# Smaller node chunks for the last 13 node tiles, and two node stages to a place in the last 32 steps

**Profile.** How to read it: one execution, slowest core, us unless ns; L and a number is a source line. 1 busy time by engine, 2 the same in 40 slices (tenths; PEclk the granted TensorE clock), 3 DMA queues, 4 the chain that set the end, 5 groups by cost and what they waited for, 6 DMA issues and landing times.

```text
span 2129.2 us, 39131 instructions
## 1 busy us (share of the span) xinstructions
PE 1716.4 (81%) x14357; PEld 1341.9 (63%) x14357; DVE 1261.2 (59%) x1969; ACT 958.7 (45%) x2107; POOL 1555.7 (73%) x1642
## 2 busy tenths in 40 slices
PE   5578677878877778878878888999878988878776
PEld 4466566667666666767767767666666665655554
DVE  6667776776776676777676777342242332433456
ACT  2256565556555555655555556332222322222323
POOL 6777777777777777777777777777777777777750
PEclk9789999899989999999999999999999999989988
DMA  7546565556655656667756756767656656756765
GB/s 226 176 144 198 182 185 184 164 188 203 195 169 184 185 190 210 191 182 224 219 183 208 233 183 208 212 217 202 178 172 190 197 175 178 177 150 174 187 139 131
DMA packets 382053, 398.81 MB, mean 187 GB/s; under 512 B 176831, under 2 KB 316091, under 8 KB 381219
## 3 DMA queue, kind: packets, MB, share of 16 engines
q1 hardware_dynamic: 313186, 208.47, 33.6%
q0 software_dynamic: 52544, 108.57, 19.2%
q10 hardware_dynamic: 16128, 79.21, 9.6%
HBM read 306.54 MB, written 89.55 MB: 186 GB/s over the span
## 4 chain that ended last, share of the span: by engine, by line
POOL 51%; issue 19%; PE 15%; DVE 12%; DMA 2%; ACT 0%; DVEq 0%; SPq 0%; ACTq 0%; POOLq 0%
POOL xg L719 50%; DVE lr L1202 4%; PE psD L1587 4%; PE psM L1465 3%; PE psC L1522 3%; DVE lr L1200 2%; PE psT L1455 2%; PE psC L1587 1%; DMA xg<-x_plus_be,src_all 1%; DVE hot L1027 1%; DVE parts_r L1061 1%; DMA ea<-in_edge_attr 1%; POOL lr L751 1%; DMA out_rows<-lr 1%; PE psT L1477 1%
## 5 line engine op out<-in xcount | busy, mean ns | idle before, releaser
L719 POOL DMA_INDIRECT xg<-x_plus_be,src_all x1568 | 1491.2, 951 | 477.9 <-issue 474.9
L1465 PE MATMUL psM<-WeT,eaT 128*128 128x128 f32 x3232 | 485.7, 298 | 154.3 <-DVE xg L1182 150.3
L1465 PEld LDWEIGHTS psM<-WeT,eaT 128*128 128x128 f32 x3232 | 437.2, 209 | 192.4 <-issue 162.1
L1182 DVE TENSOR_TENSOR xg<-psM,xg 128x512 f32<-128x512 f32 x404 | 259.3, 683 | 360.1 <-DMA xg<-x_plus_be,src_all 358.7
L833 ACT CAST cb_r<-psC 128x392 f16<-128x392 f32 x784 | 356.3, 494 | 251.9 <-PE psC L1522 244.3
L1522 PE MATMUL psC<-lr 128*128 128x196 f16 x3136 | 363.6, 254 | 125.4 <-DVE lr L1202 122.9
L803 ACT COPY eaT<-psT 128x512 f32<-128x512 f32 x404 | 237.0, 587 | 334.5 <-PE psT L1455 329.2
L1522 PEld LDWEIGHTS psC<-lr 128*128 128x128 f16 x3136 | 273.2, 102 | 172.6 <-DVE lr L1202 161.6
L1202 DVE TENSOR_TENSOR lr<-psI,keyd 128x3136 f16<-128x3136 f16 x196 | 348.6, 1778 | 0.0
L814 ACT ACTIVATE xg<-xg 128x512 f32<-128x512 f32 x404 | 253.3, 635 | 157.5 <-DVE xg L1182 131.6
L1169 DVE TENSOR_TENSOR acc<-acc,psT 128x64 f32 x202 | 44.8, 222 | 434.3 <-PE psT L1486 430.1
(11 more groups left out here) (166 smaller groups left out, 837.9 us busy)
## 6 DMA issues: line engine op xcount, KB each, us to landing
ea<-in_edge_attr SPq DMA_DIRECT2D x202, 512.0 KB
counts<-cb_r ACTq DMA_DIRECT2D x98, 784.0 KB
pn<-counts SPq DMA_DIRECT2D x108, 512.0 KB
xg<-x_plus_be,src_all POOLq DMA_INDIRECT x1568
pn<-counts SPq DMA_DIRECT2D x72, 256.0 KB
pn<-in_x SPq DMA_DIRECT2D x2, 1536.0 KB, 15.5
x_plus_be<-pn SPq DMA_DIRECT2D x2, 1536.0 KB
out_rows<-lr SPq DMA_DIRECT2D x12, 256.0 KB, 2.8
```

The costliest lines, as they stand in the source:

```text
L719: pool.indirect_dma_start(rows_[:, j, :], None, table, bass.IndirectOffsetOnAxis(ap=index[:, j:j + 1], axis=0)).then_inc(signal, 16)
L1182: nc.vector.tensor_add(m, psM[h][:, :].rearrange("p (j d) -> p j d", j=JH), m).then_inc(s_pre, 1)
L1465: ins = nc.tensor.matmul(psM[h][:, j * D:(j + 1) * D], eaT[h][:, j, :], WeT[:, :], start=True, stop=True)
```

**Timings so far.**

| | us |
|---|---|
| median of three runs | 2131.54 (2131.40 to 2132.12) |
| the profiled execution: its time | 2130.89 |
| the profiled execution: span of the trace | 2129.2 |
| TensorE matmul busy | 1716.4 (81%) |
| GpSimd busy | 1555.7 (73%) |
| VectorE busy | 1261.2 (59%) |
| ScalarE busy | 958.7 (45%) |

**Computes.**

```python
def layer0(x, src, dst, edge_attr):
    msg = relu(x[src] + edge_attr @ We.T + be)
    aggr = segment_sum(msg, dst, N)
    h = ((1 + eps) * x + aggr) @ W1.T + b1
    h = relu((h - bn_rm) * rsqrt(bn_rv + 1e-5) * bn_g + bn_b) @ W2.T + b2
    h = (h - mean(h)) * rsqrt(var(h) + 1e-5) * ln_g + ln_b
    return relu(h + x)

def layer1(x, src, dst):
    return segment_sum(x[src] @ W, dst, N) + x @ W_self

x = layernorm(x + layer0(x, src, dst, edge_attr))
x = layernorm(x + layer1(x, src, dst))
```

**Modification.** The sizes of the last chunks, in tiles, go from five of 2 and three of 1 to three of 2 and seven of 1, so there are 19 chunks in place of 17. A place in a step takes two node stages from step 170 on, before from step 186 on.

```diff
-        sizes = [4] * 9 + [2] * 5 + [1] * 3
+        sizes = [4] * 9 + [2] * 3 + [1] * 7
...
     def ticks(self, g):
-        return 2 if g >= self.G - 16 else 1
+        return 2 if g >= self.G - 32 else 1
```

**Outcome.** New time over old: 0.9981, so close to no change.

The changed kernel takes 2127.98 us (median of 20 runs, 2121.51 to 2130.87) against 2131.51 us for the kernel before, run beside it (20 runs, 2127.43 to 2136.04). The ratio is 0.9981, 95% interval 0.9974 to 0.9988: faster by 0.19%, or 4.0 us, with 2.6 to 5.5 us as bounds. The profiled execution took 2124.82 us, 3 us under the median, and its span is 2123.1 us (before 2129.2). Of these 6.1 us, 1.8 us are there already at the last gather and are no part of the change: the gathers of the two traces stand 1.5 to 1.7 us apart already in steps 157 to 169, ahead of any changed work.

A forecast was written before the change was run, and what follows sets the result against it. The prediction took GpSimd's gathers to bound the kernel from step 170 on. Its terms, -1.9 us for the wait, +0.4 for memsets and about +0.5 for pieces, summed to -1.0 us: 2130.5 us, range 2125 to 2138.

The forecast's parts named there:

- GpSimd's gathers set the loop, and their end stays: From step 170 on, gathers of 1.25 us each, eight per 10 us step, hold the kernel; the last gather's time stays.
- The stretch behind the gathers keeps its length: After the last gather, about 70 us keep their length in the main, as tiles 46, 47, 48 keep sizes and steps.
- About 2 us less of TensorE work per step ahead of the end, mostly hidden: Dense work just ahead of the end: tile 45 alone is left, 3 x 0.64 us less per step, mostly under the gathers.
- The wait for a piece of counts: The wait ending at 2063.73 us, at most 1.9 us behind the gathers' data, may shrink; entered as -1.9 us.
- Two more memsets, 0.4 us, and 26 more pieces, 0.5 us: Costs against the gain: two threshold memsets at 0.19 us each, and 26 more pieces to load in smaller packets, about 0.5 us.
- The strongest way to slower: TensorE falls behind the gathers: One-tile chunk pairs need six pieces a step from a ring of four; 1.9 us waits over four steps give 2139 us.
- the sign: Whole kernel: faster, by a sum of -1.0 us; chance of faster by over 0.2% 0.24, within 0.2% 0.50, slower 0.26.

**Why the prediction was right in its direction, and which step failed.**

The change is faster by 0.19%, interval 0.12 to 0.26%. The main cause: it takes the dense products of tiles 42 to 46 (the products with edge counts that make up the second layer's sum) earlier, so that fewer of them are left when the last tile's chain of node stages runs, and that chain decides the end. The kernel before with its own chunks and pace, but with dense runs of a single chunk allowed two steps earlier, took 2126.21 us, ratio 0.9983 (0.9974 to 0.9992): the same gain without the change. The part that is pinned down in the traces is 1.8 us: the edges end with step 201 and the loop with step 205, and at the top of step 204 VectorE adds three finished dense runs into `acc` in the midst of the last tile's stages before, and one small one after. The stretch from that tile's first VectorE stage to the first product behind the loop was 11.56 us before and 9.77 us after; with the chunks of the change and tile 46 held back one step it was 11.56 us again.

Point by point.

- *GpSimd's gathers set the loop, and their end stays.* Held. They keep their pitch of 1.25 us, and even a kernel whose TensorE and VectorE were 15 us late (the new chunks at the old pace) issued its last gather at 2057.88 us, where it was 2057.75 us before. The gathers had buffers enough for that delay.
- *The stretch behind the gathers keeps its length, because the last three chunks (tiles 46, 47, 48) keep the steps of their node stages.* This is the step that failed. From the start of the last gather to the end it was 71.45 us and became 67.14 us. The steps of the node stages are indeed the same; what else is laid into these steps is not, and I never counted it. By the plan's rules ten dense runs are added in steps 202 to 205 before, and seven after. I followed where TensorE's blocks go, and left out that each run ends in an addition of 0.69 us on VectorE, the engine of the last chain.
- *About 2 us less of TensorE work per step ahead of the end, mostly hidden.* The prices were right: two-tile runs of 1.46 us, one-tile runs of 0.82 us. Up to the last gather it is hidden, as said.
- *The wait for a piece of counts (loaded from DRAM for a dense product) would shrink by 1.9 us.* It did not: it ends 5.98 us behind the start of the last gather before, 5.95 us after (1.89 and 1.54 us behind the start of the addition of the gathers' data, from which the 1.9 us were counted). The cause is the order in the DMA queue, which the change leaves alone: the load of the last tile's x waits for a VectorE stage of tile 47 (12.0 us before, 8.0 us after), and the pieces of step 201 stand behind it. With the pieces ahead of it the kernel before took 2127.03 us (ratio 0.9982) and the changed one 2124.45 us (0.9968). The Trainium skill, "DMA: Bandwidth & Descriptors", section "Anatomy of one DMA — SWDGE (gpsimd) path", says that a semaphore wait happens on the sequencer that issues a transfer, not on the DMA engine; the trace agrees, as the pieces were issued at 2060.51 us, right behind the x load at 2060.14 us.
- *Two more memsets, 0.4 us, and 26 more pieces, 0.5 us.* The memsets were 18 in 3.24 us for 16 in 2.98 us, 0.26 us more. No run times the 26 pieces alone; they show as 6.2 us of TensorE waits between 1850 and 2060 us, where the trace before lists none, and the gathers hide them.
- *The strongest way to slower: TensorE falls behind the gathers.* Not with the change as a whole, but with half of it: the chunks alone, at the old pace, took 2145.72 us (1.0069). The addition of the last gather's data then started 19.44 us behind that gather's start, and 4.09 us before. The pace alone took 2134.10 us (1.0013). Each half is slower, the two together are faster: the small chunks need the pace, or tiles 42 to 45 run back to back and TensorE, as the traces suggest, waits at their stages; and the pace alone leaves more dense work to the end (five dense runs to add in steps 204 and 205, where there were four).

So the sum was -1.0 us and the measured difference -4.0 us: the sign came out by luck and not for the reason given, as the -1.9 us for the wait did not come and the 1.8 us of the additions were not in the sum.

What stays open is the rest, some 2 us, ahead of the last tile's first stage: from the start of the last gather to it, 16.70 us before and 14.05 us after. It goes with dense work too, for the kernel before with single chunks two steps earlier has 12.92 us there. That the pieces held behind the load of x make the difference was tried and did not come out in the traces: without the hold the two kernels are 14.42 and 9.98 us, still 4.4 us apart; their times, with ratios whose intervals overlap, do not decide it. In the traces of the kernel before and the changed one most of the 2.65 us can be placed. 0.8 us is one dense block: before, all three of step 201 run behind the wait for the held pieces, in the changed kernel two. 1.5 us are TensorE's clock: the last edge group's segments (the products that sum its messages) take 1.98 us at the half clock before and 1.09 us at the full one after, and the dense block behind them 1.46 and 0.82 us. The Trainium skill, "TensorE: Matmul & The Clock Gate", section "Part 1: The HAM clock gate", says that the half clock is the default and activity releases it; these two traces agree, as TensorE idled 5.97 us ahead of this stretch before and 3.00 and 1.98 us, with a dense block between, after. But there is one trace for each kernel, and the one with tile 46 held back had the half clock there too (1.98 us) with nearly the idle times of the changed kernel (3.01 and 2.55 us); so that the change brings the full clock there is argued and not shown.

**What to carry to other kernels.**

A plan that keeps a chain's own steps can still shorten it: count what else each engine of the last chain has to do in these steps, the small follow-up operations too (here 0.69 us for each finished run), and move that work ahead of the point where the hidden stretch ends. Two settings that were changed together are timed apart as well: here one alone cost 14.7 us, the other 2.8 us, and both together gained 4.0 us. In a queue that issues in order, a transfer that waits for a late stage belongs behind those that the next step needs (here 3.8 us in the kernel before).

**What the runs showed of the hardware.**

Pieces in smaller packets cost the queue little time. The changed kernel moves 407621 packets in place of 382053, with nearly the same bytes (398.82 and 398.81 MB), and the time that the packets of its main queue took rose from 33.6% to 34.5% of the 16 engines' span. From the DMA issues of the changed kernel's page (count, size, median us from issue to landing):

```profile
pn<-counts SPq DMA_DIRECT2D x108, 512.0 KB, 4.4
...
pn<-counts SPq DMA_DIRECT2D x48, 256.0 KB, 3.4
pn<-counts SPq DMA_DIRECT2D x69, 128.0 KB, 3.2
```

A piece of half the size lands after 3.2 us in place of 3.4 us: at these sizes a late piece costs nearly the same whatever its bytes. The Trainium skill, "DMA: Bandwidth & Descriptors", "Specifications", puts the least transfer for line rate at 512 bytes; these pieces go in runs of 512, 256 and 128 bytes, and the landing times are in line with it: half the bytes in as many runs save 1.0 us from 512 to 256 bytes and only 0.2 us from 256 to 128.
